# Attention and feed-forward: three places for probabilities, v weighed one and a half steps behind the scores

**Profiler page.** How to read it: one execution, slowest core, us unless ns; L and a number is a source line. 1 busy time by engine, 2 the same in 40 slices (tenths; PEclk the granted TensorE clock), 3 DMA queues, 4 the chain that set the end, 5 groups by cost and what they waited for, 6 DMA issues and landing times.

```text
span 864.2 us, 17436 instructions
## 1 busy us (share of the span) xinstructions
PE 771.4 (89%) x6564; PEld 344.6 (40%) x6564; DVE 709.0 (82%) x954; ACT 655.2 (76%) x1201; POOL 259.7 (30%) x327
## 2 busy tenths in 40 slices
PE   4178999999999999999999999999999999899995
PEld 2033333333333343333333433333333333346874
DVE  6487899999998878999998789999999999456672
ACT  2504888888888878888888888888888888777674
POOL 5512433633333458443301210000000000023664
PEclk9557999999999999999999999999999999999999
DMA  7921111163231102453300002422200001010101
GB/s 195 157 61 35 37 43 44 43 189 67 44 67 44 44 20 91 138 138 86 52 23 15 13 13 69 115 44 43 44 19 19 20 19 34 8 39 31 46 25 49
DMA packets 35540, 49.33 MB, mean 57 GB/s; under 512 B 13955, under 2 KB 23428, under 8 KB 34438
## 3 DMA queue, kind: packets, MB, share of 16 engines
q1 hardware_dynamic: 31074, 37.07, 18.4%
q0 software_dynamic: 2592, 9.44, 3.3%
q10 hardware_dynamic: 1796, 1.76, 0.8%
HBM read 32.25 MB, written 15.99 MB: 56 GB/s over the span
## 4 chain that ended last, share of the span: by engine, by line
PE 83%; ACT 8%; issue 4%; DVE 4%; POOL 1%; DMA 1%; ACTq 0%; POOLq 0%; DVEq 0%
PE ps L1078 32%; PE ps L1048 22%; PE ps L1060 18%; ACT pr L711 5%; PE ps L1203 3%; PE ps L1197 2%; DVE mx L840 2%; PE ps L1099 2%; ACT kx L666 1%; PE ps L1004 1%; PE ps L1140 1%; PE ps L1009 1%; DMA q_parts<-qkp 1%; PE ps L1127 1%; POOL rs L593 0%
## 5 line engine op out<-in xcount | busy, mean ns | idle before, releaser
L840 DVE TENSOR_REDUCE mx<-ps 128x2 f32<-128x1024 f32 x512 | 622.3, 1224 | 91.2 <-PE ps L1048 80.9
L711 ACT ACTIVATE pr<-ps 128x512 f32<-128x512 f32 x1024 | 556.5, 595 | 95.3 <-PE ps L1060 94.5
L1078 PE MATMUL ps<-pr,vst 128*9 128x256 f32 (+1 forms) x3840 | 311.6, 396 | 0.0
L1048 PE MATMUL ps<-kx,qx 62*128 62x512 f32 x1024 | 259.2, 505 | 28.1 <-ACT dn_y L670 19.0
L1060 PE MATMUL ps<-qx,kx 64*128 64x512 f32 x1024 | 225.2, 424 | 44.8 <-ACT pr L711 44.7
L1048 PEld LDWEIGHTS ps<-kx,qx 62*128 62x128 f32 x1024 | 98.0, 189 | 253.9 <-issue 206.0
L1060 PEld LDWEIGHTS ps<-qx,kx 64*128 64x128 f32 x1024 | 109.2, 184 | 95.0 <-ACT pr L711 73.8
L551 POOL CAST mparts<-mt 128x32 fp32r<-128x32 f32 x32 | 6.7, 211 | 415.9 <-DVE mt L855 415.9
L1078 PEld LDWEIGHTS ps<-pr,vst 128*9 128x9 f32 x3840 | 57.0, 88 | 118.5 <-issue 62.3
L692 ACT COPY osb<-ps 128x512 f32<-128x512 f32 x32 | 18.8, 586 | 24.4 <-PE ps L1078 24.4
L1203 PE MATMUL ps<-wdn,wst 128*128 128x128 f32 x256 | 32.6, 278 | 0.8 <-ACT wst L729 0.8
(11 more groups left out here) (102 smaller groups left out, 393.9 us busy)
## 6 DMA issues: line engine op xcount, KB each, us to landing
kx<-k_parts SPq DMA_DIRECT2D x64, 128.0 KB, 4.3
qx<-q_parts SPq DMA_DIRECT2D x124, 64.0 KB, 3.1
q_parts<-qkp SPq DMA_DIRECT2D x21, 256.0 KB, 5.4
wst<-L_ffn_up_weights POOLq DMA_DIRECT2D x9, 512.0 KB, 4.3
wst<-L_ffn_down_weights POOLq DMA_DIRECT2D x9, 512.0 KB, 4.1
k_parts<-qkp SPq DMA_DIRECT2D x8, 512.0 KB, 4.9
o_sums<-osb SPq DMA_DIRECT2D x128, 18.0 KB
o_in<-o_sums SPq DMA_DIRECT2D x16, 144.0 KB
```

The source lines that it names most:

```text
L711: nc.scalar.activation(pr[:, 2 * (s % 2) + n // 2, n % 2, :], ps[:, SCORE_BANKS[scores.place("s", s, n)], :], ACT.Exp).then_inc(exp_done, 1)
L840: nc.vector.tensor_reduce(mx[:, c // STEPS % 2, :, c % STEPS, k], ps[:, MAX_BANKS[maxima.place("max", c, k)], :], AX.X, ALU.max).then_inc( ...
L1048: nc.tensor.matmul(banks[:, side, :], side_rows(qx, SROWS, side)[:, g, j, t * P:(t + 1) * P], side_rows(kx, SROWS, side)[:, g, j, k * 512: ...
L1078: last = nc.tensor.matmul(ps[32 * h:32 * h + VW, 5, t], vst[:, b % 2, kt, g, h, :], pr[:, 2 * (s % 2) + h // 2, h % 2, t], start=(kt == 0) ...
```

**Old kernel.**

- time, median of 3: 866.66 us (865.73 to 867.94)
- the profiled execution: 866.02 us, span 864.2 us
- TensorE busy: 771.4 us, 89%
- VectorE busy: 709.0 us, 82%, of which the maxima (L840) 622.3
- ScalarE busy: 655.2 us, 76%, of which the exponentials (L711) 556.5
- chain that ended last: TensorE 83%, ScalarE 8%, issue 4%, VectorE 4%
- copies of o (L692), 32: 18.8 us busy, 24.4 us idle before them, for L1078
- VectorE's waits for L1048, 80 to 740 us: 64.7 us in 50
- granted TensorE clock: 0.80 in 0 to 40 us, 0.50 in 40 to 70, 0.91 in 70 to 100, then 1.00
- copying of ones into `kx` (L666): 27.05 to 37.69 us

**Task.**

```python
x = x + layernorm(attention(layernorm(x)))          # x: 4 x 1024 x 128, fp32
x = x + layernorm(ffn(layernorm(x)))

def attention(x):                                   # 16 heads of 8
    q, k, v = split(x @ W_qkv + b_qkv)
    energy = einsum('bqhe,bkhe->bqhk', q, k)
    attn = softmax(energy) / sqrt(128)
    return einsum('bihv,bvhd->bihd', attn, v) @ W_out + b_out

def ffn(x):                                         # hidden 512
    h = butterfly(x @ W_exp + b_exp, up_weights)    # 9 stages of 2x2 mixes
    h = butterfly(gelu(h + up_bias), down_weights)
    return h @ W_con + b_con + down_bias
```

**Modification.**

`pr` gets a third place. TensorE weighs the second half of step s-2 and the first half of step s-1 in step s, where it weighed both halves of step s-1; in the first step of a unit's keys the one full-width weighing now stands where the second half stood. ScalarE copies o in the second step of the next unit instead of the first. The maxima's matmuls are issued with side 1 ahead of side 0; the scores stay in the order 0, 1. At the start ScalarE copies `dn_y` before it loads q and copies the ones, and SyncE issues the loads of unit 1 only when those of unit 0 have landed.

```diff
-        pr = sb("pr", [P, 4, 2, QH])
+        pr = sb("pr", [P, 6, 2, QH])
...
             load_k(0, 0)
+            sp.wait_ge(k_loaded[0], LOAD)
+            sp.wait_ge(q_loaded[0], LOAD)
             load_unit(1)
...
+            act.wait_ge(setup_mm, 2)
+            nc.scalar.copy(dn_y[:, 1, :], ps[:, 4, :]).then_inc(setup_copied, 1)
             act.wait_ge(q_stored[0], QST)
             for side in range(2):
                 for rep in range(PARTS):
...
-            act.wait_ge(setup_mm, 2)
-            nc.scalar.copy(dn_y[:, 1, :], ps[:, 4, :]).then_inc(setup_copied, 1)
...
                     act.wait_ge(exp_scores, HG * s + n + 1)
-                    if n == 0 and s > 1:
-                        act.wait_ge(pv_done, s - 1)
-                    nc.scalar.activation(pr[:, 2 * (s % 2) + n // 2, n % 2, :],
+                    if n == 0 and s > 2:
+                        act.wait_ge(pv_done, s - 2)
+                    nc.scalar.activation(pr[:, 2 * (s % 3) + n // 2, n % 2, :],
                                          ps[:, SCORE_BANKS[scores.place("s", s, n)], :], ACT.Exp).then_inc(exp_done, 1)
-                    if n == 1 and s % STEPS == 0 and s > 0:
+                    if n == 1 and s % STEPS == 1 and s > 1:
                         copy_o(s // STEPS - 1)
...
-            def max_pair(c, k):
+            def max_side(c, k, side):
...
-                for side in range(2):
-                    nc.tensor.matmul(banks[:, side, :], side_rows(qx, SROWS, side)[:, g, j, t * P:(t + 1) * P],
-                                     side_rows(kx, SROWS, side)[:, g, j, k * 512:(k + 1) * 512],
-                                     start=True, stop=True).then_inc(max_scores, 1)
...
+                nc.tensor.matmul(banks[:, side, :], side_rows(qx, SROWS, side)[:, g, j, t * P:(t + 1) * P],
+                                 side_rows(kx, SROWS, side)[:, g, j, k * 512:(k + 1) * 512],
+                                 start=True, stop=True).then_inc(max_scores, 1)
...
             def weigh_v(s, part):
+
                 u, kt = s // STEPS, s % STEPS
                 b, g = u // (2 * NG), u % NG
-                if kt == 0 and part == 1:
+                if s < 0 or (kt == 0 and part == 0):
                     return
                 t = slice(0, QH) if kt == 0 else slice(part * QH // 2, (part + 1) * QH // 2)
-                if part == 0:
+                if part == 0 or kt == 0:
                     pe.wait_ge(exp_done, HG * (s + 1))
...
-                                            pr[:, 2 * (s % 2) + h // 2, h % 2, t],
+                                            pr[:, 2 * (s % 3) + h // 2, h % 2, t],
                                             start=(kt == 0), stop=(kt == STEPS - 1 and part == 1))
-                if kt == 0 or part == 1:
+                if part == 1:
                     last.then_inc(pv_done, 1)
...
             for c in range(LEAD):
-                max_pair(c, 0)
-                max_pair(c, 1)
+                for k in range(2):
+                    for side in (1, 0):
+                        max_side(c, k, side)
...
             for s in range(TOTAL):
-                if s + LEAD < TOTAL:
-                    max_pair(s + LEAD, 0)
-                score_pair(s, 0)
-                if s > 0:
-                    weigh_v(s - 1, 0)
-                if s + LEAD < TOTAL:
-                    max_pair(s + LEAD, 1)
-                score_pair(s, 1)
-                if s > 0:
-                    weigh_v(s - 1, 1)
+                for j in range(2):
+                    if s + LEAD < TOTAL:
+                        max_side(s + LEAD, j, 1)
+                        max_side(s + LEAD, j, 0)
+                    score(s, 2 * j)
+                    score(s, 2 * j + 1)
+                    weigh_v(s - 2 + j, 1 - j)
...
+            weigh_v(TOTAL - 2, 1)
             weigh_v(TOTAL - 1, 0)
             weigh_v(TOTAL - 1, 1)
```

More of the change, by code:

```diff
@@ L1033, in place_read @@
                     pe.wait_ge({"max": max_read, "exp": exp_done, "piece": piece_read}[by], count)
-            def max_pair(c, k):
+            def max_side(c, k, side):
                 u, r = c // STEPS, c % STEPS
                 g, j, t = u % NG, r // QT, r % QT
[L1038 to L1045, removed]
-                banks = ps[:, MAX_BANKS[maxima.place("max", c, k)], :]
-                for side in range(2):
-                    nc.tensor.matmul(banks[:, side, :], side_rows(qx, SROWS, side)[:, g, j, t * P:(t + 1) * P],
-                                     side_rows(kx, SROWS, side)[:, g, j, k * 512:(k + 1) * 512],
-                                     start=True, stop=True).then_inc(max_scores, 1)
@@ L1052, in score_pair @@
-            def score_pair(s, j):
+                if side == 1:
+                    if c == STEPS and k == 0:
+                        pe.wait_ge(ones_copied, 2)
+                        pe.wait_ge(zeros_ready, 4)
+                    if r == 0 and k == 0:
+                        pe.wait_ge(q_loaded[g], LOAD * (u // NG + 1))
+                        if u // NG % 2 == 0:
+                            pe.wait_ge(k_loaded[g], LOAD * (u // (2 * NG) + 1))
+                    place_read(maxima.before("max", c, k))
@@ L1053, in score_pair, with score @@
+                banks = ps[:, MAX_BANKS[maxima.place("max", c, k)], :]
+                nc.tensor.matmul(banks[:, side, :], side_rows(qx, SROWS, side)[:, g, j, t * P:(t + 1) * P],
+                                 side_rows(kx, SROWS, side)[:, g, j, k * 512:(k + 1) * 512],
+                                 start=True, stop=True).then_inc(max_scores, 1)
+            def score(s, n):
                 u, kt = s // STEPS, s % STEPS
-                g = u % NG
-                if kt == 0 and j == 0:
+                g, j, side = u % NG, n // 2, n % 2
+                if kt == 0 and n == 0:
@@ L1056, in score_pair @@
                     pe.wait_ge(m_loaded[u % 2], MLOAD * (u // 2 + 1))
[L1057 to L1063, removed]
+                if side == 0:
+                    place_read(scores.before("s", s, n))
+                    place_read(scores.before("s", s, n + 1))
@@ L1065, in weigh_v @@
+                nc.tensor.matmul(ps[:, SCORE_BANKS[scores.place("s", s, n)], :],
+                                 side_rows(kx, ROWS, side)[:, g, j, kt * P:(kt + 1) * P],
+                                 side_rows(qx, ROWS, side)[:, g, j, :],
+                                 start=True, stop=True).then_inc(exp_scores, 1)
             def weigh_v(s, part):
```

**Outcome.** Faster: a run takes 3.4% less time than it did.

The changed kernel takes 837.05 us (836.07 to 838.41, median of 4) against 866.82 us before, a ratio of 0.9658 with a 95% interval of 0.9639 to 0.9676: 29.8 us less. The profiled execution has a span of 835.3 us, 28.9 less than before.

A forecast was written before the change was run, and what follows sets the result against it. TensorE and VectorE were taken as level and full in regular halves, a unit bounded below by VectorE's 19.95 us. Sum: 866.7 - 37 (boundaries) - 8 (start) + 0.6 (end) = 822 us, range 811 to 840.

The forecast's parts named there:

- What bounds a regular half step: Regular half steps of the attention: TensorE at 1.26 us and VectorE at 1.24 us are level, both full.
- The wait for the last weighing: At each boundary between units: ScalarE's wait of 0.77 us for the last weighing, ahead of copying o, goes.
- the boundary term: At boundaries between units: a unit falls from 21.48 to about 20.3 us, 1.2 us over 31 boundaries, 37 us.
- The start: Before the attention: maxima can begin near 30.5 us, where TensorE waited until 38.35; that stage moves forward by 8 us.
- The end: At the end of the attention: half a weighing more, which adds 0.6 us.
- The strongest rival: Side order 1, 0, 0, 1 lengthens each of 512 halves by 0.1 us: 51 us more, 873 us; chance of slower 0.05.
- The third place: Third place for probabilities in regular halves: frees them of their tie to ScalarE, but they hardly gain.

**Why the prediction was right in its direction and too large.**

The measured 837.05 us lie in the predicted range of 811 to 840 us but 15 us above the predicted 822. The main cause of the 29.8 us gained is the boundary between units: the time from one unit to the next fell from 21.46 to 20.60 us, 25.3 us over the 29 intervals between the first and the last, because ScalarE no longer stands still for the last weighing of v with two exponentials of the next step still to do. With only the copy of o moved behind these exponentials in the kernel before, the time was 850.3 us instead of 866.8. The earlier start of the attention gave 7.0 us, of which 1.7 were lost again right behind it, and 1.7 were lost at the end of the attention and behind it. So of the 44.4 us that the prediction took off, 28.9 arrived between the two profiled executions. Of the 15.5 us missing, 11.7 lie at the boundaries, 2.7 at the start and 1.1 at the end.

**What bounds a regular half step.** The prediction took TensorE and VectorE as level and full, 1.25 us per half, and so no gain there from the third place. Right: the chain of waits has 1.26 us for a half before and after, and the starts of the maxima's matmuls lie 1.25 us apart in both.

**The wait for the last weighing.** The prediction said that the 0.77 us would go. It did: ScalarE's idle time ahead of the copies of o fell from 24.4 to 0.9 us. Moving the copy of o behind the fourth exponential in the old kernel, with nothing else changed, brought the interval to 20.89 us and the time to 850.3 us. That is two thirds of the gain per unit, 0.57 of 0.86 us. There TensorE still waits 0.47 us for the copy, because the first weighing of the new unit comes right behind it. The changed kernel, which weighs half a step later, has no such wait, and its interval is 20.60. That the later weighing alone gives these last 0.29 us was read from the traces and not tried by itself.

**The size of the boundary term.** This is the step that failed: 1.2 us over 31 boundaries, 37 us, were forecast, 0.86 us were measured. The estimate that 0.2 to 0.4 us of the copy of o reach TensorE was borne out: with the copy in the changed kernel cut to one column (0.17 instead of 0.59 us) the interval fell by 0.23 us and the time to 830.8 us. What the sum lacked is the first weighing of a unit, which is not divided. In the second step of a unit the second half has no weighing, and the half behind it has the whole, 0.98 instead of 0.55 us. In the empty half TensorE cannot run ahead: its next scores wait 0.63 us for an exponential that empties a bank. Dividing this weighing into halves, with the copy left as it is, took 0.12 us off the interval, as the weighing then waited for the copy of o. The time stayed at 836.8 us, since in the profiled execution 1.6 of the 2.0 us gained went again in the last interval, where the granted clock was lower for some 3 us. With copy and division together the interval was 20.07 us and the time 823.3 us. The two hide each other: 0.23 and 0.12 us alone, 0.53 together, of the 0.65 us that separate the changed kernel from sixteen regular halves (19.95). The remaining 0.12 us were not traced.

**The start.** Forecast was a gain of 8 us, with the maxima beginning near 30.5 us, some 3 us after the loads of q are issued. They began at 31.41 instead of 38.35, 6.9 us earlier: the loads took 3.9 to 4.2 us to land. With the old order at the start put back into the changed kernel the time was 846.0 us, 9.0 more. This is not the worth of the start alone. In the profiled executions the difference is 8.4 us: 7.9 ahead of the first fold of the maxima (the small reduce in which VectorE ends a unit's maxima), less 1.55 in the interval behind it, and 2.1 in the last interval, where that kernel waits longer for row maxima and then runs at a lower granted clock for some 3 us. So the start itself is worth 6.3 us in these traces, and 5.3 between the kernel before and the changed one.

The 1.55 us go with TensorE's granted clock. It came to the full 2.4 GHz at about 77 us with the early start and about 81 us with the late one, so an attention that begins 7.8 us earlier finds the lower level (1.2 GHz) for longer. The first full-width weighing took 1.89 us at that level against 1.04. But the clock varies by itself: with the old start and only the copy of o moved, this interval was as long as with the early start, 25.24 us. That the early start costs these 1.55 us is therefore not shown.

**The end.** The prediction asked 0.6 us for the extra half weighing. All that lies behind the last fold of the maxima takes 0.4 us more than before. A wait that was not foreseen stands ahead of them: before the first scores of the last-but-one unit TensorE waits 1.91 us for that unit's row maxima. They go through DRAM behind the loads of o, which SyncE issues once the copy of o is stored, and this store is now one step later: the row maxima are issued 5.6 us after the loads of o, where it was 8.1 before. The chain of waits in the changed kernel:

```profile
695.40 8.66 DMA m_rows<-mparts
...
704.35 1.51 DMA qx<-m_rows
...
705.90 0.49 PE ps L1062 x2
```

In a regular unit the second of the two transfers is issued 2.5 us after the first, as SyncE's lines in the timeline show:

```profile
420.16 1.07 SPq L361 DMA_DIRECT2D m_rows<-mparts  x2
...
422.65 0.53 SPq L365 DMA_DIRECT2D qx<-m_rows  x2
```

The wait falls into the last interval, which is 1.3 us longer than before. The Trainium skill, "DMA: Bandwidth & Descriptors", section "Queues, rings and completion order", says that each DMA engine takes the descriptors of a ring in their order; the trace agrees as far as the small transfer, 16 KB, took 8.66 us behind four of 144 KB. That the order alone does it was not tried.

**The strongest rival.** The prediction feared that the new order of the sides, two matmuls in a row on the same rows, might lengthen every half by 0.1 us. The regular halves are as long as before, 1.25 us, so no such price shows. The order was not changed alone. What it does by itself was not measured, and together with the later weighing it left the halves within about 0.01 us of what they were.

**The third place.** The regular step is no shorter with it, but the later weighing cannot do without it: with two places the changed kernel took 1016.6 us, since in the traced steps the first exponential then waits 0.83 us for a weighing that TensorE issues in the same step, and TensorE's scores wait 0.43 us for the exponential.

**What to carry to other kernels.**

Where one engine copies a finished accumulator between work that others wait for, look first at what it could do before it waits: moving a single copy by two instructions gave 16.8 us here, over half of what the whole change gave. When work is shifted from one slot of a tight pipeline to the next, ask whether the emptied slot can be used; if another engine paces it, the fuller slot costs more than the empty one gives back. Here, with the copy out of the way, dividing the weighing was worth 0.30 us of the 0.43 by which it was too long. Causes that hide each other, like the copy and the undivided weighing, show their size only when both are removed.

**What was not expected of the hardware.**

The granted clock at the start does not follow the work closely. In the kernel before it was 0.93 from 72 to 76 us, 0.63 from 76 to 80 and full from 80 us. In the old kernel with only the copy of o moved, whose start is the same, it was 0.50 from 60 to 80 us, 0.77 from 80 to 84, then full, and its first interval took 25.24 us instead of 23.73. A difference of 1.5 us between two profiles of this kernel may be no more than that.

The same holds at the end of the attention. In five kernels TensorE waited 1.9 to 2.6 us there for row maxima. With the waits of 1.91, 2.2 and 2.3 us (the changed kernel, the one with the copy of one column, the one with both edits) the granted clock stayed at 1.00. With 2.22 us (the weighing in halves) and 2.61 us (the old start) it fell to 0.50 for some 3 us, and the last interval was 23.3 and 23.8 us instead of 21.5 to 21.7.
